# A decoder layer on one core: keys, values and selection of the memory stage written in another form, and the second norm of tiles 4 to 15 done inside the attention loop

**Trace summary.** One profiled execution on the slowest core, in us unless ns is written; L12 is line 12 of the kernel. 1 busy time (PEld: TensorE's weight loads), 2 busy tenths in 40 slices (PEclk: granted clock), 3 DMA queues, 4 the chain that ended last, 5 costly groups with the idle time before them and its releaser, 6 DMA issues.

```text
span 754.9 us, 13695 instructions
## 1 busy us (share of the span) xinstructions
PE 667.9 (88%) x4832; PEld 518.4 (69%) x4833; DVE 413.3 (55%) x949; ACT 279.2 (37%) x567; POOL 218.2 (29%) x220
## 2 busy tenths in 40 slices
PE   0999996999999879999866899999954999999995
PEld 0944444667766666766544788888844999999995
DVE  5459996666556655415734455565545445444441
ACT  1378882122222343111542555555431333232320
POOL 1900003767777641006410000001002222323221
PEclk9999997999999998578958999999975999999998
DMA  7000001121111039000033000000054001101110
GB/s 253 1 0 0 1 1 42 45 60 43 42 42 42 21 124 381 0 1 2 1 121 102 9 16 17 16 16 17 23 173 149 27 26 41 33 29 41 24 28 0
DMA packets 38364, 37.93 MB, mean 50 GB/s; under 512 B 6791, under 2 KB 34764, under 8 KB 38316
## 3 DMA queue, kind: packets, MB, share of 16 engines
q1 hardware_dynamic: 33036, 32.11, 12.9%
q0 software_dynamic: 2208, 5.14, 2.4%
q10 hardware_dynamic: 3072, 0.05, 0.2%
HBM read 26.79 MB, written 5.13 MB: 42 GB/s over the span
## 4 chain that ended last, share of the span: by engine, by line
PE 54%; issue 17%; DVE 13%; POOL 10%; ACT 3%; DMA 2%; POOLq 0%; SPq 0%; DVEq 0%; ACTq 0%
PE banks L2040 11%; PE banks L2051 11%; DVE arena L1021 5%; PE banks L1904 3%; PE banks L1927 2%; POOL arena L438 2%; PE banks L1932 2%; PE banks L1945 2%; DVE arena L1033 2%; POOL arena L423 2%; PE banks L1941 2%; PE banks L1545 2%; PE banks L1569 2%; PE banks L1880 2%; PE banks L1749 1%
## 5 line engine op out<-in xcount | busy, mean ns | idle before, releaser
L2051 PE MATMUL banks<-arena,prob_b 128*128 x368 | 83.1, 379 | 0.0
L2040 PE MATMUL banks<-ybuf 128*128 128x128 f32 x560 | 80.6, 280 | 0.0
L2040 PEld LDWEIGHTS banks<-ybuf 128*128 128x128 f32 x560 | 74.1, 197 | 1.1
L2051 PEld LDWEIGHTS banks<-arena,prob_b 128*128 128x128 f32 x368 | 68.2, 190 | 8.4
L1569 PE MATMUL banks<-featT,ybuf 128*128 128x512 f32 x160 | 71.2, 608 | 0.5 <-DVE dts L997 0.5
L919 ACT ACTIVATE prob_b<-banks,gate_w 128x128 f32<-128x128 f32 x92 | 26.3, 369 | 118.6 <-PE banks L2040 118.6
L575 POOL DMA_INDIRECT out<-featT,dts x23 | 23.4, 1018 | 122.5 <-DVE featT L1502 117.2
L1569 PEld LDWEIGHTS banks<-featT,ybuf 128*128 128x128 f32 x160 | 31.3, 196 | 39.7 <-issue 39.5
L1318 DVE TENSOR_REDUCE ybuf<-banks 128x12 f32<-128x1848 f32 (+1 forms) x32 | 46.2, 1442 | 22.4 <-PE banks L1904 22.4
L555 POOL TENSOR_TENSOR xres<-xres,ybuf 128x256 f32 x16 | 11.6, 726 | 151.9 <-DVE ybuf L1338 151.9
L1021 DVE SCALAR_TENSOR_TENSOR arena<-arena,conv_w 128x512 f32<-128x512 f32 x72 | 49.0, 753 | 7.7 <-ACT arena L624 7.7
(11 more groups left out here) (347 smaller groups left out, 1409.1 us busy)
## 6 DMA issues: line engine op xcount, KB each, us to landing
arena<-W1T SPq DMA_DIRECT2D x8, 1024.0 KB, 13.2
arena<-W2T SPq DMA_DIRECT2D x8, 1024.0 KB, 10.8
arena<-arena SPq DMA_DIRECT2D x16, 384.0 KB, 3.1
xres<-x SPq DMA_DIRECT2D x4, 512.0 KB, 5.8
x_rows<-xres SPq DMA_DIRECT2D x16, 128.0 KB, 2.3
ybuf<-attn_in_wT SPq DMA_DIRECT2D x1, 1288.0 KB, 11.5
featT<-b SPq DMA_DIRECT2D x8, 128.0 KB, 3.6
w_out<-attn_out_wT SPq DMA_DIRECT2D x1, 512.0 KB, 12.7
```

The source lines that it names most:

```text
L2040: m = pe.matmul(bank[2 * p + half][:, f * P:(f + 1) * P], w1_now[k][p][:, (4 * half + f) * P:(4 * half + f + 1) * P], xsT[:, p, k, :], sta ...
L2051: m = pe.matmul(bank[4 + p][:, 0:D], hidT[:, p, f, :], w2_of[:, ds(e * NFF + f, 1), :].rearrange("p a n -> p (a n)"), start=(f == 0), stop ...
```

**Timings so far.**

| | before |
|---|---|
| median of 3 runs (lowest to highest) | 756.82 us (755.05 to 765.13) |
| the profiled execution | 756.66 us, span 754.9 us |
| PE busy | 667.9 us (88%) |
| PEld (weight load) busy | 518.4 us (69%) |
| DVE (VectorE) busy | 413.3 us (55%) |
| ACT (ScalarE) busy | 279.2 us (37%) |
| POOL (GpSimd) busy | 218.2 us (29%) |
| mean granted TensorE clock | 0.929 |

**Task.**

```python
x = x + ssm_with_memory(layernorm(x))
x = x + cross_attention(layernorm(x), ctx, mask)
x = x + experts(layernorm(x))          # 8 experts, the best one of each token
...
# memory of the first block, for each of the two sequences (y: the state-space output)
scores = sigmoid(relu(y @ scorer_w1.T) @ scorer_w2.T)
pool   = (the 50 highest-scored tokens of y whose score is over 0.5) @ summ_w.T
logits = (y @ q_w.T) @ (pool @ k_w.T).T / 4      # masked beyond the count
retrieved = softmax(logits) @ (pool @ v_w.T)
gate   = sigmoid(concat([y, retrieved]) @ gate_w.T)
y      = y + gate * retrieved * (mean(scores) > 0.3 and count > 0)
...
# cross attention: 16 heads of 16, 154 keys, with biases
q, k, v = h @ q_w.T + q_b, ctx @ k_w.T + k_b, ctx @ v_w.T + v_b
scores  = where(mask > 0, -inf, q @ k.T / 4)
out     = softmax(scores) @ v
```

**Modification.** Memory stage:
- A group of keys is computed for both sequences in one product (308 columns), four groups instead of eight. The mask is no longer added by a product; eight small transfers, issued by ScalarE, write the mask rows into the finished keys.
- The value bias is no longer added by a product: VectorE adds it when it copies the values out of PSUM (ScalarE copied them before).
- The selection has the one-hot matrix as its stationary side and 256 columns of y as its moving side. Its result (50 x 256) is copied by ScalarE and turned by TensorE.
- The order on TensorE differs: parts of the second sequence's ranking lie between the steps of the first one's memory, and `head(1)` stands ahead of `memory_sides(1)`.

Second norm:
- Only tiles 0 to 3 (two pairs) are normed and turned in the last two steps of the loop over pairs.
- Tiles 4 to 15 are normed, turned and copied one at a time inside the attention loop, four tiles ahead of the tile whose probabilities are made.

```diff
# ScalarE
-            for n in range(B * NG):
-                b, g = n // NG, n % NG
-                act.wait_ge(S("keys_mm"), n + 1)
-                act.activation(keys[:, b, g, :], bank[6 + n % 2][:, 0:LK], ACT.Identity,
+            for g in range(NG):
+                act.wait_ge(S("keys_mm"), g + 1)
+                act.activation(keys[:, :, g, :], bank[6 + g % 2][:, 0:B * LK].rearrange("p (b n) -> p b n", b=B), ACT.Identity,
                                bias=bias_cols[:, 1, g:g + 1], scale=0.25).then_inc(S("keys_ready"), 1)
+            for b in range(B):
+                for h in range(GH):
+                    act.dma_start(keys[32 * h + HD:32 * h + HD + 1, b, :, :], mask_row[:, b * LK:(b + 1) * LK].unsqueeze(1).broadcast_to([1, NG, LK])
+                                  ).then_inc(S("keys_masked"), 16)
...
+            def norm_tile(t):
+                act.wait_ge(S("ln2_cols"), t // TB + 1)
+                if t >= 6:
+                    act.wait_ge(S("ln2_turned"), t - 3)
+                act.activation(hrow[:, t % 2, :], xres[:, t, :], ACT.Identity, bias=nrm[:, 1, t:t + 1], scale=nrm[:, 0, t:t + 1]
+                               ).then_inc(S("ln2_ready"), 1)
+
+            def keep_tile(t):
+                act.wait_ge(S("ln2_turned"), t - 1)
+                if t >= 7:
+                    act.wait_ge(S("route_mm"), t - 6)
+                act.activation(featT[:, :, t * P:(t + 1) * P], bank[7][:, D:2 * D].rearrange("p (k n) -> p k n", k=KD), ACT.Copy
+                               ).then_inc(S("hT_ready"), 1)
...
                 if n >= 6:
-                    norm_rows(2 * n - 12, (4 * n - 24, 4 * n - 23))
-                    norm_rows(2 * n - 11, (4 * n - 22, 4 * n - 21))
+                    norm_pair(n - 6)
                 keep_attnT(n)
                 if n >= 6:
-                    keep_hT(2 * n - 12)
+                    keep_pair(n - 6)
                 if n + 1 < NT // 2:
                     exp_logits(n + 1)
-                if n >= 6:
-                    keep_hT(2 * n - 11)
             tanh_gates(NT // 2 - 1)
-            row_sd2(1)
-            norm_rows(4, (8,))
-            norm_rows(5, (10,))
-            keep_hT(4)
-            norm_rows(6, (12,))
-            norm_rows(7, (14,))
-            keep_hT(6)
...
             for t in range(2):
                 keep_q_rows(t)
                 keep_q(t)
+            norm_tile(4)
+            row_sd2(1)
...
                     keep_q(t + 2)
+                if t + 4 < NT:
+                    keep_tile(t + 4)
                 exp_scores(t)
+                if t + 5 < NT:
+                    norm_tile(t + 5)

# VectorE
+            def keep_values(b):
...
+                dve.tensor_tensor(v_main[0:KM, b, :, 0:HD], bank[6][0:KM, 0:D].rearrange("p (h d) -> p h d", d=HD),
+                                  v_b[0:KM, :].rearrange("p (h d) -> p h d", d=HD), ALU.add).then_inc(S("v_main_ready"), 1)
...
             place_tokens(0)
+            keep_values(0)
             score_cols(1)
...
             place_tokens(1)
+            keep_values(1)
...
-            row_cols2(1)
-            dve.wait_ge(S("ln2_cols"), 2)
-            norm_row(4)
-            norm_row(5)
-            norm_row(6)
-            keep_hT(5)
-            norm_row(7)
-            keep_hT(7)
...
             def keep_logits(t):
                 dve.wait_ge(S("route_mm"), t + 1)
+                dve.wait_ge(S("hT_ready"), min(t + 6, NT - 2))
...
+                if t == 1:
+                    row_cols2(1)

# TensorE
             def select(b):
                 pe.wait_ge(S("onehot_ready"), b + 1)
+                for k in range(TB):
+                    m = pe.matmul(bank[4 + b][0:POOL, P:P + D], onehot[:, b * TB + k, :], y_tok[:, b * TB + k, :],
+                                  start=(k == 0), stop=(k == TB - 1))
+                m.then_inc(S("select_mm"), 1)
...
             for k in range(TB):
-                keys_of(k)
+                if k % 2 == 0:
+                    keys_of(k // 2)
                 rank_cols(0, k)
...
             values_of(0)
             select(0)
             mean_scores(1)
+            rank_cols(1, 0)
+            rank_cols(1, 1)
+            turn_pool(0)
+            rank_cols(1, 2)
             memory_sides(0)
+            for k in range(3, TB):
+                rank_cols(1, k)
             values_of(1)
-            for k in range(TB):
-                rank_cols(1, k)
...
+            def turn_tile(t):
+                pe.wait_ge(S("ln2_ready"), t - 1)
+                if t >= 7:
+                    pe.wait_ge(S("x3T_ready"), t - 6)
+                for k in range(KD):
+                    m = pe.transpose(bank[7][:, D + k * P:D + (k + 1) * P], hrow[:, t % 2, k * P:(k + 1) * P], ident[:, :])
+                m.then_inc(S("ln2_turned"), 1)
...
+            pe.wait_ge(S("score_tanh"), B)
+            head(0)
+            select(1)
+            pe.wait_ge(S("vals_ready"), 1)
+            head(1)
+            turn_pool(1)
             pe.wait_ge(S("v_main_ready"), B)
             pe.wait_ge(S("v_tail_ready"), B)
-            pe.wait_ge(S("keys_ready"), B * NG)
-            head(0)
-            select(1)
             memory_sides(1)
             pe.wait_ge(S("vals_ready"), B)
-            head(1)
             for n in range(NT // 2):
                 turn_attn(n)
                 if n >= 6:
-                    turn_rows2(2 * n - 12)
+                    turn_pair(n - 6)
                 if n + 2 < NT // 2:
                     head(n + 2)
                 retrieve(n)
-                if n >= 6:
-                    turn_rows2(2 * n - 11)
-            for n in range(4, 8):
-                turn_rows2(n)
-            pe.wait_ge(S("hT_ready"), 6)
-            pe.wait_ge(S("hT_ready_dve"), 2)
...
+            pe.wait_ge(S("gate_tanh"), NT // 2)
             scores(0, 0)
             scores(0, 1)
             turn_max(0)
+            pe.wait_ge(S("upd_ready"), NT // 2)
             for t in range(NT):
...
                     turn_queries(t + 2)
+                if t + 4 < NT:
+                    turn_tile(t + 4)
                 if t >= 3:
                     route(t - 3)
```

More of the change, by code:

```diff
@@ L48 @@
     "nat_kept", "w_sk_kept", "w_valT_kept", "w_key_kept", "w_vgate_kept", "w_val_kept",
-    "ecum_exp", "dec_exp", "wend_exp", "gn_sd", "bias_ready_1", "bias_ready_2",
+    "ecum_exp", "dec_exp", "wend_exp", "gn_sd", "bias_ready_1", "bias_ready_2", "pool_rows_1", "pool_rows_2",
     "ln2_sd_1", "ln2_sd_2", "ln3_sd",
@@ L53 @@
     "ones_set", "mask_init", "masks_set_1", "masks_set_2", "masks_set_3", "pos_set", "state_set",
-    "bias_rows_zero_1", "bias_rows_cleared_1", "bias_rows_zero_2", "bias_rows_cleared_2",
+    "bias_rows_zero_1", "bias_rows_cleared_1",
     "counters_set",
@@ L57 @@
 PE_EVENTS = (
-    "dt_mm", "nat_turned", "w_sk_mm", "w_valT_mm", "w_key_mm", "w_vgate_mm", "w_val_mm", "cum_mm_1", "cum_mm_2", "bias_turned", "count_mm_1", "count_mm_2", "found_mm",
+    "dt_mm", "nat_turned", "w_sk_mm", "w_valT_mm", "w_key_mm", "w_vgate_mm", "w_val_mm", "cum_mm_1", "cum_mm_2", "bias_turned", "pool_turned_1", "pool_turned_2", "count_mm_1", "count_mm_2", "found_mm",
 )
@@ L196, in build @@
         pool_tokT = cut([B, KD, POOL])
+        pool_rows = wk_pad[:, 0, :].rearrange("p (b d) -> p b d", b=B)
         GW = D + POOL
@@ L210, in build @@
         vbias = cut([B, POOL])
+        v_b = cut([D])
         bias_rows = cut([2 * GH * 32])[0:NG, :].rearrange("g (a h c) -> g a h c", a=2, h=GH)
@@ L244, in build @@
         VOID = 4096.0
-        HT_BANK = (7, 7, 7, 7, 7, 0, 1, 2)
+        hrow = ybuf[:, 2 * FF:2 * FF + 2 * D].rearrange("p (a d) -> p a d", a=2)
         VAL_BANK = (2, 7)
@@ L263, in build @@
         mask_row = rows1[:, B * LK:2 * B * LK]
-        vb_row = rows1[:, 2 * B * LK:2 * B * LK + D]
-        mask_sel = rows1[:, 2 * B * LK + D:2 * B * LK + D + P]
         xinv = sb("xinv", [P, 2, XH])
@@ L359, in _ @@
                              (mask_i[:, :], a["mask"].rearrange("b k -> (b k)").unsqueeze(0)),
-                             (vb_row[:, :], a["v_b"].unsqueeze(0))):
+                             (v_b, a["v_b"].partition_broadcast(P))):
                 sp.dma_start(dst, src).then_inc(S("x_w_loaded"), 16)
@@ L363, in _ @@
                 sp.dma_start(ctxT[:, b, :, :], a["ctxT"][b].rearrange("(k p) n -> p k n", p=P)).then_inc(S("x_w_loaded"), 16)
-            sp.wait_ge(pool_once, at("bias_rows_cleared_2"))
+            sp.wait_ge(pool_once, at("bias_rows_cleared_1"))
             for n, name in enumerate(("q_b", "k_b")):
@@ L480, in _ @@
             pool.memset(bias_rows[:, 1, :, HD + 1:HD + 2], -4.0).then_inc(pool_once, reached("bias_rows_cleared_1"))
-            pool.memset(mask_sel[:, :], 0.0).then_inc(pool_once, reached("bias_rows_zero_2"))
-            pool.wait_ge(pool_once, at("bias_rows_zero_2"))
```

(103 more changed lines are left out.)

**Forecast.** The order of work on TensorE was taken to set the time where the change acts. The sum was 756.8 - 7 - 13.5 + 4.4 = 740.7 us, taken as 740 us, range 731 to 749 us.

**After the run.** The kernel now needs 4.5% less time.

| | before | after |
|---|---|---|
| median (lowest to highest), 4 runs each | 759.32 us (755.05 to 765.13) | 723.80 us (722.50 to 731.39) |
| the profiled execution | 756.66 us, span 754.9 us | 722.88 us, span 721.1 us |
| PE busy | 667.9 us (88%) | 641.5 us (89%) |
| DVE busy / ACT busy | 413.3 / 279.2 us | 410.7 / 279.1 us |
| mean granted TensorE clock | 0.929 | 0.959 |

The ratio of the times is 0.9548, with a 95% interval of 0.9451 to 0.9645: the kernel is about 34 us faster. The forecast was 740 us, with a range of 731 to 749 us. The gain is about twice the one that was forecast.

The account below looks back on a forecast made before the run.

Parts of the forecast that it names:

- the memory stage: Keys, values, selection and memory before the loop: mask and bias products go, turning selected rows adds about 1 us; 7 us less.
- the pricing of what leaves: In the memory stage: eight mask products take 4.7 us and the value bias products 3.5 us, and both go.
- The selection: In the memory stage: 32 short products become 16 long ones at about the same time; turning the rows adds about 1 us.
- Before the attention loop: Last two memory pairs need 10 to 12 us instead of 15.4; first query product no longer waits 8.75 us; 13.5 us less.
- The attention loop: Twelve tiles get two more turnings each on TensorE, at 0.37 us per tile: 4.4 us more; ScalarE has room.
- The strongest way to slower: In the attention loop: copying turned tiles delays exponentials, twelve stalls of 2 us or more, about 764 us; slower by over 2%: 0.04.

**Why the prediction missed.**

The kernel came out 16 us faster than forecast, under the range. The three terms of the sum were a memory stage 7 us shorter, the stretch before the attention scores 13.5 us shorter, and the attention loop 4.4 us longer. The first was off by 13.8 us and the last by 3.7 us, and both errors made the forecast too high.

**The cause of the miss: the memory stage, 20.8 us shorter instead of 7 us.** The stage went from 55.00 to 34.23 us. The step that failed is the pricing of what leaves: the prediction took the mask and bias products at their own time, 4.7 + 3.5 = 8.2 us, and left the rest of the stage at the durations it had. But most of those durations were taken at the lower level of TensorE's clock (1.2 GHz of 2.4): it held for 37.3 us of the stage before and for 3.4 us after. The change of the clock was a term that the sum didn't have. TensorE was busy for 53.5 of the 55.0 us, so the mean granted clock times the length gives roughly the work, in time at the full level. Before it is 55.00 x 0.66 = 36.3 us, after 34.23 x 0.95 = 32.5 us. So by this estimate some 4 us of the gain are work, and 17 us are clock: 18.7 us lost to the lower level before, 1.7 us after.

**What held the clock down: the products with one row.** The mask and bias products contract over a single row. With only them left out of the kernel before, the memory stage fell from 55.00 to 35.10 us and the kernel took 736.4 us beside 754.0 us. The other way round, with twelve useless products of one row added to the kernel after, the stage took 43.77 us and the kernel 736.4 us; with the same twelve products at 128 rows the stage took 35.58 us and the kernel 725.8 us. TensorE was about equally busy in both, for 13.6 and 13.5 us of a 14 us window, at a clock of 0.53 and of 1.00. So it is shown that products with one row bring the lower level on, and that neither the number of the products nor their place does. In the kernel after, the twelve cost the stage 9.5 us and not the 19.9 us that it gained without them before: how much they cost depends on what lies around them, and by what rule the chip lowers the clock is not shown.

The Trainium skill, "TensorE: Matmul & The Clock Gate", Part 1, says that the clock follows how busy TensorE has been and falls to 1.2 GHz when it idles. The trace of before doesn't agree with that if busy is read off the profile: TensorE was busy 26.83 of 26.90 us at the lower level. The measurement decides here: a busy share near 100% in the profile doesn't prove the full clock.

**The selection: right.** It was held that 16 long products cost about as much as 32 short ones. At the full level they took 3.58 and 3.52 us, and putting the old form back into the kernel after left its memory stage at 34.21 us, beside 34.23 us. The kernel before with the new form alone took 754.4 us beside 754.0 us.

**Before the attention loop: right.** It was held that the last two pairs get shorter with one norm pair each and that the first query product needn't wait for the last update, together 13.5 us. Measured: 30.03 to 16.53 us, and the same with this half of the change alone, which took 744.5 us, some 10 us less than before. The steps held too: from the fifth memory update to the last it took 10.7 us instead of 15.4 us (10 to 12 us forecast), and to the first query product 9.3 us instead of 24.2 us. That is 14.9 us, of which the low clock took some back, as forecast: the first query product took 2.02 us at a clock of 0.50, and 1.12 us before at 1.00.

**The attention loop: mis-sized, 0.7 us instead of 4.4 us.** Twelve tiles at 0.37 us was the price of a pair of turnings behind scores with 32-row operands. In the place where the change put them they delay the weight load behind them by 0.22 us, and by the next scores 0.07 us of that is left. A steady tile went from 8.94 to 9.02 us. This is read from the two timelines; no run isolated it. With the norms' half alone the loop took 1.5 us more.

**The strongest way to slower** was a stall of 2 us or more in each of twelve tiles, because copying the turned tile would delay the exponentials. It didn't come: ScalarE's busy time per tile rose from 4.77 to 5.52 us of 9.02 us, and the tile grew by 0.08 us.

The parts don't add up exactly in the timed runs: 17 us without the one-row products and 10 us with the norms' half are 27 us of 34 us, with intervals of some 3 us on each part and 7 us on the whole. In the traces they do better: with the one-row products left out and the old norms kept, the stretch with the norms took 32.39 us and not 30.03 us, so on top of that the new norms can save 15.9 us there.

**What to carry to other kernels.**

Read the granted clock of every stretch before pricing it, above all where TensorE looks fully busy: here a stage with 97% busy time ran at a mean clock of 0.66, and by the estimate above the clock, not the work, made up 17 of the 20.8 us by which it got shorter. Where such a stage has products with one row (a bias or a mask added through TensorE), try it without them and look at the clock: add the bias in the copy out of PSUM, or write the mask with a transfer. And price a small operation at the place where it will stand, behind its new neighbours and beside the waits that are already there.

**What the runs showed of the hardware that was not expected.**

- The granted clock of TensorE was 0.53 over a window of 14 us in which it was busy for 13.56 us, with one-row products among its work, and 1.00 with the same products at 128 rows. Numbers of rows in between were not tried in these products; a steady tile of the attention loop, which has many products over 32 rows, ran at 1.00.
- A product with one row isn't cheaper: two products with 154 float32 columns took 0.72 us from start to start with one row and 0.52 us with 128 rows, both at the full level. The trace shows where: with 128 rows the weight load began 0.26 us ahead of the first product (285.78 and 286.04 us), with one row both began at 290.63 us. The Trainium skill, "TensorE: Matmul & The Clock Gate", "Why this matters for your kernels", has a product over 32 rows take the same time as one over 128; for one row the trace has it longer by 0.2 us a pair.
- The first key product came at 284.9 or 285.4 us in two of the profiled executions and at 288.1 to 289.5 us in the others, though nothing ahead of it differs in these kernels. That is 4 us of spread between executions. Most of it arises early: between two products of the state-space block at 21.9 and 39.2 us of the span, the execution with 128-row products gained 3.1 of its 4.6 us on after. From 20 to 25 us TensorE was busy all the time in both and got 39 matmul instructions done in the one and 26 in the other, though the profile grants both a clock of 1.00 there. It is why the stages, and not the spans alone, were compared.
